# Six rooms instead of three for pairs of softmax rows and for their transposes, in an attention and feed-forward kernel on one core

## The chip, the cores and the metric

One NeuronCore of one Trainium2 chip runs the whole program. The metric is the device time of one execution in microseconds; the figure to predict is the median over runs of the changed kernel, where the kernel before has a median of 338.39 us over three runs.

## What is computed

A gated block on 1024 rows of x (4 sequences of 256, 256 channels) with 1024 rows of context. The attention mixes all 1024 queries with all 1024 keys, in 16 heads of 16 channels. Queries, keys, values and probabilities are rounded to quantised grids, and the feed-forward weights are looked up in a table of 16 values.

```
q = q16(layernorm(x) @ Wq + bq) ; k, v = q8(ctx @ Wkv + bkv)      per head, rounded to +-127 steps
p = softmax(q k^T) ; p = round(p / (max(p)/255)) * max(p)/255     per row of 1024 keys
x = x + tanh(g_xattn) * ((p v) @ Wp + bp)
h = silu(ln(x) @ lut[gate_idx]^T) * (ln(x) @ lut[up_idx]^T)       256 -> 688
x = x + tanh(g_ffn) * (h @ lut[down_idx]^T)                       688 -> 256
```

## The kernel before, in words

The rows are cut into 8 tiles of 128 queries. After a start of some 47 us (loads, projections, keys and values) one loop runs over 128 units, u = 16 t + h: tile t (0 to 7), head h (0 to 15). "Loop t" below means the 16 units of tile t. Every engine walks through the same units in an order written out by hand, each with its own body `beside(u)` for the other work of that unit:

- TensorE: `scores(u)` (L918) multiplies keys and queries of one head into one of the score banks S, 128 x 1024 floats. Until unit 34 (`TRIPLE`) there are two such banks, from then on three, and `scores` runs two units ahead: in unit u it issues `scores(u + 2)`. Then comes `times_v(u - 6)` (L941), probabilities times values, for the unit six back (`LAG`); in heads 2, 6, 8 and 13 (`LATE_PV`) it stands behind the unit's other work. `times_v` waits for the transposed probabilities of its pair. In the unit ahead of a transpose of O it also waits until ScalarE has copied oT (`OTR` = 7, so at head 8). `beside` adds, for the tiles before, the projection of the output (`project_o`, head 11, L966), gate and up (L973), down (L982), the query projection of a later tile (L882, head 12), and six small products that touch the array (`TOUCH`, L1040, in heads 0, 4 and 10).
- VectorE: `max_unit(u)` (L754) takes the row's extreme from the score bank, which is the bias of the exponential. After it, `beside` has the residual and its statistics (`residual`, L769 to L778) at head 12, behind `max_unit` of that head and in front of that of head 13, and small operations on queries.
- ScalarE: `exp_unit(u)` (L582) writes the row of probabilities, rounded to 16-bit integers, into a room of `probs`; two units (one pair, p = u // 2) share a room. Its first unit of a pair waits until the transpose that read this room earlier has landed (L579). `beside` has copies out of PSUM: gate and up after heads 4, 7 and 10 (L614, L616), oT after head 8 (L598), qz after head 13 (L556).
- SyncE issues the transfers, one queue for all of them: for each pair `transpose_probs(p)` (L293 to L298), a DMA transpose from the room in `probs` to a room in `probsT`. It waits for both exponentials of the pair and (L296) for the products with values of the pair three before, since those read the room in `probsT`. In each loop one transpose of queries (L290, behind the pair of heads 2 and 3) and one store of a finished tile (L316, before that pair, from loop 3 on) stand in the same queue.
- GpSimd quantises queries, multiplies gate by up, and runs the Newton steps of the second norm.

During units 2 to 31 the feed-forward weights are decoded beside the attention: `spread[0]` and `spread[1]` (22,016 bytes a partition each) hold the indices, VectorE marks places in them (`mark_places`, L745, 30 pieces), TensorE picks, ScalarE and GpSimd add up. The last mark stands in unit 30. After that nobody reads `spread`.

Rooms before: `NPAIR` = 3. Pair p uses room p % 3 of `probs` (all in `work`) and room p % 3 of `probsT` (in `work`, in `ctxT_sb`, in `zq_both`), each 4,096 bytes a partition; the profile tells the three transposes apart by the target. After the last unit a tail finishes the last two tiles (from about 302 us on).

Of the kernel before, what the change touches and what calls it, by code (L numbers as in the profile page):

```python
# [6 lines left out]
def gated_cross_attention_and_lut_ffn(  # L7
# [17 lines left out]
    fp32, fp16, bf16 = mybir.dt.float32, mybir.dt.float16, mybir.dt.bfloat16  # L25
    u16, i32 = mybir.dt.uint16, mybir.dt.int32
    ALU = mybir.AluOpType
    ACT = mybir.ActivationFunctionType
# [5 lines left out]
    KEYS = ctxT.shape[1]  # L34
    H = 16
    D = C // H
# [26 lines left out]
    NP = len(PIECES)  # L63
    PARTS = PG * CC * IR
    HOTS = 2
    NPAIR = 3
    DEC = 3
    TRIPLE = 2 * H + 2
# [7 lines left out]
    with ExitStack() as ctx:  # L76
# [6 lines left out]
        def sem(name):  # L83
            return ctx.enter_context(nc.semaphore(name))
# [13 lines left out]
        spread = [sb(f"spread{i}", [P, IC], bf16) for i in range(2)]  # L98
# [42 lines left out]
        zq_both = sb("zq_both", [P, 2, 2 * C], fp32)  # L141
# [33 lines left out]
        ebias = [sb(f"ebias{i}", [P, 1], fp32) for i in range(3)]  # L175

        work = sb("work", [P, 8, KEYS], u16)
        kparts = [work[:, 2 * b:2 * b + 2, :].rearrange("p a n -> p (a n)").bitcast(fp16).rearrange(
            "p (h j e d) -> p h j e d", h=H, j=2, e=4) for b in range(KB)]
        probs = [work[:, 2 * i:2 * i + 2, :] for i in range(NPAIR)]  # L180
        probsT = [a.rearrange("p (j b n) -> p j b n", j=2, b=BLK) for a in
                  (work[:, 6:8, :].rearrange("p a n -> p (a n)"), ctxT_sb[:, 1, :].bitcast(u16),
                   zq_both[:, :, :].rearrange("p a n -> p (a n)").bitcast(u16))]

        S = [pb(f"S{i}", [P, KEYS], fp32) for i in range(3)]
        A = pb("A", [P, 2 * C], fp32)
# [12 lines left out]
            yn_ready yT_ready yT_stored  # L199
            gate_up_ready gate_up_stored tanh_ready gated_ready h_ready down_ready res_ready stored""".split()  # L200
        s = {n: sem(n) for n in names}
        probsT_landed = [sem(f"probsT_landed{i}") for i in range(NPAIR)]
        qT_landed = [sem(f"qT_landed{i}") for i in range(2)]
        in_ctx = sem("in_ctx")
        in_idx = [sem(f"in_idx{m}") for m in range(MATS)]
# [30 lines left out]
        def score_buffer(u):  # L236
            return S[u % 2] if u < TRIPLE else S[(u - TRIPLE + 2) % 3]

        def buffer_before(u):

            if u < 2 or u == TRIPLE:
                return None
            return u - 2 if u < TRIPLE else u - 3

        def decode_bank(i):
            return S[2][:, (i % 2) * 2 * C:(i % 2 + 1) * 2 * C]
# [17 lines left out]
        @block.sync  # L264
        def _(sp):
            sp.dma_start(ctxT_sb[:, 0, :], ctxT[0:P, :]).then_inc(in_ctx, 16)
            sp.dma_start(ctxT_sb[:, 1, :], ctxT[P:C, :]).then_inc(in_ctx, 16)
            sp.dma_start(x_sb[:, 0, :], x[0:P, :]).then_inc(s["in_x0"], 16)
            sp.dma_start(idx_sb[0], idx[0, :, :]).then_inc(in_idx[0], 16)
            sp.dma_start(entry[:, :], lut.unsqueeze(0).broadcast_to([IR, VG, VP])).then_inc(s["in_entry"], 16)  # L270
            sp.dma_start(group_sb[:, :], group).then_inc(s["in_entry"], 16)
            sp.dma_start(x_sb[:, 1:NT, :], x.rearrange("(t p) c -> p t c", p=P)[:, 1:NT, :]).then_inc(s["in_x"], 16)
            for m in range(1, MATS):
                sp.dma_start(idx_sb[m], idx[m, :, :]).then_inc(in_idx[m], 16)

            def transpose_keys(b):
                sp.wait_ge(s["kparts_ready"], b + 1)
                sp.dma_start_transpose(keysT[:, :, b * P:(b + 1) * P].bitcast(u16),
                                       work[:, 2 * b:2 * b + 2, :].rearrange("p a n -> p (a n)")).then_inc(s["kT_landed"], 16)

            def transpose_v(m):
                sp.wait_ge(s["vint_ready"], V_ORDER.index(m) + 1)
                sp.dma_start_transpose(vint[:, :, m * P:(m + 1) * P].bitcast(u16),
                                       vTint[:, m, :].bitcast(u16)).then_inc(s["vint_landed"], 16)

            def transpose_q(n):
                sp.wait_ge(s["qparts_ready"], n + 1)
                if n >= 2:
                    sp.wait_ge(s["scores_ready"], (n - 1) * H)
                sp.dma_start_transpose(qT[n % 2][:, :, :].bitcast(u16),  # L290
                                       qparts[:, :, :, :, :].rearrange("p h r e d -> p (h r e d)").bitcast(u16)).then_inc(qT_landed[n % 2], 16)

            def transpose_probs(p):  # L293
                sp.wait_ge(s["probs_ready"], 2 * p + 2)
                if p >= NPAIR:
                    sp.wait_ge(s["pv_ready"], 2 * (p - NPAIR + 1))  # L296
                sp.dma_start_transpose(probsT[p % NPAIR].rearrange("p j b n -> p (j b) n"),
                                       probs[p % NPAIR].rearrange("p j n -> p (j n)")).then_inc(probsT_landed[p % NPAIR], 16)  # L298

            def keep_indices(m):  # L300
                sp.wait_ge(s["idx16_ready"], m + 1)
                sp.dma_start(idx_dram[m, :, :].rearrange("a b -> (a b)").rearrange("(p n) -> p n", p=P),
                             idx16[:, m, :]).then_inc(kept[m], 16)

            def spread_indices(m, c):

                sp.wait_ge(kept[m], 16)
                if m >= 2:
                    sp.wait_ge(s["hot_ready"], len([q for q in PIECES if q[0] <= m - 2]))
                cols = slice(0, HEAD_COLS[m]) if c == 0 else slice(HEAD_COLS[m], IC)  # L310
                sp.dma_start(spread[m % 2][:, cols], idx_dram[m, :, cols].unsqueeze(1).broadcast_to(
                    [IR, VG, cols.stop - cols.start])).then_inc(in_spread[m][c], 16)

            def store(t):
                sp.wait_ge(s["res_ready"], t + 1)
                sp.dma_start(out[t * P:(t + 1) * P, :], x_sb[:, t, :]).then_inc(s["stored"], 16)  # L316

            keep_indices(0)
            spread_indices(0, 0)
            keep_indices(1)  # L320
            keep_indices(2)
            for b in range(KB):
                transpose_keys(b)
            transpose_q(0)
            spread_indices(0, 1)
            for m in V_ORDER:
                transpose_v(m)
            for u in range(NU):
                t, h = divmod(u, H)
                if u % 2:  # L330
                    transpose_probs(u // 2)
                if u in SPREADS:
                    spread_indices(*SPREADS[u])
                n = queries_at(u - 8)
                if n is not None:
                    transpose_q(n)
                if t >= 3 and h == STORE:
                    store(t - 3)
            for t in range(NT - 3, NT):
                store(t)  # L340
            sp.wait_ge(s["stored"], 16 * NT)
# [171 lines left out]
        def _(act):  # L513
# [60 lines left out]
            def exp_unit(u):  # L574
                t, h = divmod(u, H)
                act.wait_ge(s["bias_ready"], u + 1)
                p, j = divmod(u, 2)
                if p >= NPAIR and j == 0:
                    act.wait_ge(probsT_landed[p % NPAIR], 16 * (p // NPAIR))  # L579
                if t >= 2 and h == 0:  # L580
                    act.wait_ge(s["o_step"], t - 1)
                nc.scalar.activation(probs[p % NPAIR][:, j, :], score_buffer(u)[:, :], ACT.Exp, bias=ebias[u % 3][:, :], scale=-1.0,  # L582
                                     accum_out=psum_of_exp[t % 2][:, h:h + 1]).then_inc(s["probs_ready"], 1)

            def store_parts(i):
# [255 lines left out]
        def _(pe):  # L841
# [80 lines left out]
            def times_v(u):  # L922
                t, h = divmod(u, H)
                p, j = divmod(u, 2)
                pe.wait_ge(probsT_landed[p % NPAIR], 16 * (p // NPAIR + 1))
                if u == 0:
                    pe.wait_ge(s["vint_landed"], 16 * CC)
                if h == 0 and t:
                    pe.wait_ge(s["onorm_ready"], t)

                tl, hl = divmod(u + LAG - 1, H)
                if u + LAG < NU:
                    n = queries_at(u + LAG - 1)
                    if n is not None:
                        pe.wait_ge(s["qz_ready"], n + 1)
                    if tl and hl == OTR:
                        pe.wait_ge(s["oT_stored"], tl)
                    if tl >= 2 and hl == YTR:
                        pe.wait_ge(s["yT_stored"], tl - 1)
                for i in range(BLK):  # L940
                    last = nc.tensor.matmul(O[:, h * D:(h + 1) * D], probsT[p % NPAIR][:, j, i, :].bitcast(fp16),  # L941
                                            vint[:, i, h * D:(h + 1) * D], start=(i == 0), stop=(i == BLK - 1))
                last.then_inc(s["pv_ready"], 1)

# [179 lines left out]
```

## Time and profile before

| what | us |
|---|---|
| median of three runs (338.03, 338.39, 341.05) | 338.39 |
| the profiled execution, its device time | 337.15 |
| its span, first to last instruction | 335.4 |
| busy in the span: TensorE / VectorE / ScalarE / GpSimd | 249.2 / 236.4 / 207.9 / 166.9 |

Times of rows are microseconds from the span's start. In a timeline row the figures are start, duration, engine and line, then operation, target <- source, the number of merged instructions, and in brackets how long the engine had stood idle before it and what ended that. A matmul's end is modelled. For a DMA on SPq the duration is that of the issue, not of the transfer. In a table of windows, the granted TensorE clock is a share of 2.4 GHz (1.00), so that 0.50 is 1.2 GHz.

### The profile page before, as it was taken

Reading aid. Unit: us, or ns where it says so; the run is one execution under the profiler, and the core shown is the slowest. Engines: PE = TensorE matmul, PEld = TensorE weight load, DVE = VectorE, ACT = ScalarE, POOL = GpSimd, SP = SyncE. Lnnn points to the kernel's source line nnn. Section 1 sums busy time; section 2 is a strip of 40 time slices with the busy share of each in tenths; the row PEclk is TensorE's granted clock in tenths of the full one; section 3 lists DMA queues with packets and bytes.
Section 4 is the critical chain, followed back from the end, with each engine's and each line's share of the span. In section 5 each row is a group of like instructions: output and inputs, shape, how many; then the busy total and the mean of one; then the engine's idle time right before and its main releaser. Section 6 shows DMA issues by size and latency. Waiting matters only on the chain. (4 is left out here: it accounts for less than half of the span.)

```text
span 335.4 us, 7192 instructions
## 1 busy us (share of the span) xinstructions
PE 249.2 (74%) x2672; PEld 172.3 (51%) x2672; DVE 236.4 (70%) x477; ACT 207.9 (62%) x386; POOL 166.9 (50%) x329
## 2 busy tenths in 40 slices
PE   7993037778136479698997799699699699887765
PEld 7651015455123246376565467367457457557664
DVE  2799456999426799788897698499499569770200
ACT  1345039756316476778796799589679569872212
POOL 1566801989408244782672384275365243343635
PEclk9998555655557557679999999999999879997979
DMA  7868999999979968869999999999999979985000
GB/s 282 281 205 211 201 220 184 199 195 179 221 141 215 184 126 127 127 119 165 175 201 181 184 174 194 178 165 190 197 140 190 215 133 200 171 155 113 2 16 16
DMA packets 166406, 56.79 MB, mean 169 GB/s; under 512 B 161378, under 2 KB 164580, under 8 KB 165604
## 3 DMA queue, kind: packets, MB, share of 16 engines
q1 hardware_dynamic: 164704, 55.15, 88.5%
q10 hardware_dynamic: 1668, 1.18, 1.1%
q8 instruction: 21, 0.34, 0.4%
q14 instruction: 13, 0.11, 0.1%
HBM read 13.85 MB, written 2.11 MB: 48 GB/s over the span
## 5 line engine op out<-in xcount | busy, mean ns | idle before, releaser
L582 ACT ACTIVATE work<-S,ebias 128x1024 uint16<-128x1024 f32 x128 | 141.9, 1111 | 78.6 <-DVE ctxT_sb L754 63.9
L754 DVE TENSOR_SCALAR_CACHE_REDUCE ctxT_sb<-S 128x1024 f16<-128x1024 f32 x128 | 152.7, 1218 | 33.6 <-PE S L918 33.1
L918 PE MATMUL S<-keysT,qT 64*128 64x512 f16 x256 | 56.9, 444 | 46.2 <-DMA qT<-qparts 29.1
L452 POOL TENSOR_TENSOR vT<-vT 128x256 f32<-128x256 f32 x24 | 17.5, 727 | 70.7 <-ACT vT L614 70.7
L918 PEld LDWEIGHTS S<-keysT,qT 64*128 64x128 f16 x256 | 12.4, 95 | 66.7 <-ACT work L582 24.0
L745 DVE TENSOR_SCALAR marks<-spread,group_sb 128x1280 bf16<-128x1280 bf16 (+3 forms) x60 | 34.5, 616 | 7.3 <-issue 4.8
L426 POOL TENSOR_TENSOR parts<-parts 128x160 f32<-128x160 f32 (+3 forms) x30 | 15.9, 530 | 29.9 <-ACT parts L591 29.8
L1001 PE MATMUL S<-pickers,marks 128*128 128x48 bf16 (+1 forms) x536 | 24.7, 207 | 4.8 <-DVE marks L745 3.5
L982 PE MATMUL B<-wd,vT 128*128 128x256 f32 x96 | 26.8, 406 | 1.4 <-POOL vT L456 0.7
L1001 PEld LDWEIGHTS S<-pickers,marks 128*128 128x128 bf16 (+1 forms) x536 | 21.9, 113 | 8.5 <-issue 4.2
L973 PE MATMUL B<-yT,wg 128*128 128x128 f32 x144 | 25.7, 302 | 0.2
L582 ACT ACTIVATION_READ_ACCUMULATOR work<-S,ebias 128x1 f32 x128 | 25.0, 195 | 0.0
L973 PE MATMUL B<-yT,wu 128*128 128x128 f32 x144 | 22.4, 279 | 0.0
L973 PEld LDWEIGHTS B<-yT,wg 128*128 128x128 f32 x144 | 19.2, 194 | 4.5 <-ACT yT L604 1.8
L941 PEld LDWEIGHTS A<-vint,ctxT_sb 128*128 128x128 f16 x336 | 11.9, 98 | 17.9 <-issue 14.4
L941 PE MATMUL A<-vint,ctxT_sb 128*128 128x16 f16 x336 | 15.2, 172 | 7.2 <-ACT oT L598 2.4
L941 PEld LDWEIGHTS A<-vint,zq_both 128*128 128x128 f16 x336 | 12.0, 98 | 16.1 <-issue 12.2
L941 PE MATMUL A<-vint,zq_both 128*128 128x16 f16 x336 | 15.1, 172 | 6.5 <-DMA zq_both<-work 3.0
L982 PEld LDWEIGHTS B<-wd,vT 128*128 128x128 f32 x96 | 16.8, 194 | 5.7 <-POOL vT L456 1.6
L941 PE MATMUL A<-vint,work 128*128 128x16 f16 x352 | 15.6, 171 | 5.5 <-ACT oT L598 3.6
L941 PEld LDWEIGHTS A<-vint,work 128*128 128x128 f16 x352 | 12.4, 97 | 13.9 <-issue 11.8
L973 PEld LDWEIGHTS B<-yT,wu 128*128 128x128 f32 x144 | 19.4, 196 | 0.0
(138 smaller groups left out, 420.5 us busy)
## 6 DMA issues: line engine op xcount, KB each, us to landing
spread<-idx_dram SPq DMA_DIRECT2D x2, 1472.0 KB, 10.1
spread<-idx_dram SPq DMA_DIRECT2D x2, 1376.0 KB, 9.7
spread<-idx_dram SPq DMA_DIRECT2D x2, 1280.0 KB, 8.7
idx_dram<-idx SPq DMA_DIRECT2D x3, 344.0 KB, 8.2
ctxT_sb<-ctxT SPq DMA_DIRECT2D x2, 512.0 KB, 4.3
out<-x_sb SPq DMA_DIRECT2D x8, 128.0 KB, 2.4
x_sb<-x SPq DMA_DIRECT2D x1, 896.0 KB, 13.0
wg<-idx SPq DMA_DIRECT2D x1, 688.0 KB, 7.2
```

The lines of the kernel that those rows point to most:

```text
L426: pool.tensor_tensor(part(0), part(0), part(1), ALU.add).then_inc(s["sum_step"], 1)
L452: pool.tensor_tensor(gu[:, 1, :], gu[:, 0, :], gu[:, 1, :], ALU.mult).then_inc(s["gated_ready"], 1)
L582: nc.scalar.activation(probs[p % NPAIR][:, j, :], score_buffer(u)[:, :], ACT.Exp, bias=ebias[u % 3][:, :], scale=-1.0, accum_out=psum_of_e ...
L745: last = nc.vector.tensor_scalar(target, source, group_sb[:, v:v + 1], None, ALU.is_equal)
L754: nc.vector.tensor_scalar(junk[:, u % 2, :], score_buffer(u)[:, :], math.log(PMAX), None, ALU.add, ALU.min, accum_out=ebias[u % 3][:, :]). ...
L918: last = nc.tensor.matmul(score_buffer(u)[:, c * HALF:(c + 1) * HALF], qT[t % 2][c * R:(c + 1) * R, h, :], keysT[c * R:(c + 1) * R, h, :], ...
L941: last = nc.tensor.matmul(O[:, h * D:(h + 1) * D], probsT[p % NPAIR][:, j, i, :].bitcast(fp16), vint[:, i, h * D:(h + 1) * D], start=(i == ...
L973: last = nc.tensor.matmul(bank[:, half + j * P:half + (j + 1) * P], w[:, k, c * P:(c + 1) * P], yT[:, k, :], start=(k == 0), stop=(k == CC ...
L982: last = nc.tensor.matmul(B[:, 0:C], hT[:, c * P:(c + 1) * P], wd[:, c, :], start=(c == 0), stop=(c == FCH - 1))
L1001: last = nc.tensor.matmul(target, hot[i % HOTS][v][:, first:first + rows], pickers[:, v, :, :], start=(v == 0), stop=(v == VP - 1))
```

## The change

From pair 17 on (unit 34, where the third score bank comes in as well) there are six rooms of each kind. The three new rooms of `probs` are slices of `spread[0]`, those of `probsT` slices of `spread[1]`. Pairs 17, 18, 19 take rooms 3, 4, 5, pair 20 takes room 0, and so on in turn. Each room of `probsT` has its semaphore, so there are six. The waits of ScalarE and SyncE now look at the pair that used the same room last. ScalarE waits once, in unit 34, until all marks have been made (the last reader of `spread`). Sizes, the order of every engine's instructions and all other work are as before.

```diff
-        probs = [work[:, 2 * i:2 * i + 2, :] for i in range(NPAIR)]
+        late_room = [[spread[i][:, 2 * j * KEYS:2 * (j + 1) * KEYS].bitcast(u16) for j in range(NPAIR)] for i in range(2)]
+        probs = [work[:, 2 * i:2 * i + 2, :] for i in range(NPAIR)] + \
+                [a.rearrange("p (j n) -> p j n", j=2) for a in late_room[0]]
...
-                   zq_both[:, :, :].rearrange("p a n -> p (a n)").bitcast(u16))]
+                   zq_both[:, :, :].rearrange("p a n -> p (a n)").bitcast(u16), *late_room[1])]
...
-        probsT_landed = [sem(f"probsT_landed{i}") for i in range(NPAIR)]
+        probsT_landed = [sem(f"probsT_landed{i}") for i in range(2 * NPAIR)]
...
+        DEEP = TRIPLE // 2
+        def pair_buffer(p):
+            return p % NPAIR if p < DEEP else (p - DEEP + NPAIR) % (2 * NPAIR)
+        def pair_turn(p):
+            return len([i for i in range(p) if pair_buffer(i) == pair_buffer(p)])
+        def pair_before(p):
+            return max([i for i in range(p) if pair_buffer(i) == pair_buffer(p)], default=None)
...
-                if p >= NPAIR:
-                    sp.wait_ge(s["pv_ready"], 2 * (p - NPAIR + 1))
-                sp.dma_start_transpose(probsT[p % NPAIR].rearrange("p j b n -> p (j b) n"),
-                                       probs[p % NPAIR].rearrange("p j n -> p (j n)")).then_inc(probsT_landed[p % NPAIR], 16)
+                i, before = pair_buffer(p), pair_before(p)
+                if before is not None:
+                    sp.wait_ge(s["pv_ready"], 2 * (before + 1))
+                sp.dma_start_transpose(probsT[i].rearrange("p j b n -> p (j b) n"),
+                                       probs[i].rearrange("p j n -> p (j n)")).then_inc(probsT_landed[i], 16)
...
-                if p >= NPAIR and j == 0:
-                    act.wait_ge(probsT_landed[p % NPAIR], 16 * (p // NPAIR))
+                if pair_turn(p) and j == 0:
+                    act.wait_ge(probsT_landed[pair_buffer(p)], 16 * pair_turn(p))
+                if u == TRIPLE:
+                    act.wait_ge(s["hot_ready"], NP)
...
-                pe.wait_ge(probsT_landed[p % NPAIR], 16 * (p // NPAIR + 1))
+                pe.wait_ge(probsT_landed[pair_buffer(p)], 16 * (pair_turn(p) + 1))
```

## Rows read from the trace of the kernel before

**Rows 1.** Busy time by engine, from head 10 of loop 2 to head 10 of loop 3

```profile
core 0: us, PE busy (x) PEld busy (x) DVE busy (x) ACT busy (x) POOL busy (x), PEclk, DMA share, GB/s
157.60:185.20 27.60, 23.47 (x257) 15.86 (x256) 23.08 (x45) 21.91 (x42) 13.61 (x26) 1.00 1.09 184
```

**Rows 2.** Waits of ScalarE between 147 and 303 us

```profile
ACT work L582 <- DMA zq_both<-work: 5.7, 2, 3.3
ACT work L582 <- DMA ctxT_sb<-work: 4.9, 4, 3.5
ACT work L582 <- DMA work<-work: 2.1, 2, 1.1
```

**Rows 3.** Timeline of ScalarE, exponential of head 10 in loops 3, 4, 5 and 6

```profile
185.19 1.11 ACT L582 ACTIVATE work<-S,ebias 128x1024 uint16<-128x1024 f32 x1 [2.42 <-DMA zq_both<-work]
212.59 1.11 ACT L582 ACTIVATE work<-S,ebias 128x1024 uint16<-128x1024 f32 x1 [3.48 <-DMA ctxT_sb<-work]
239.24 1.11 ACT L582 ACTIVATE work<-S,ebias 128x1024 uint16<-128x1024 f32 x1 [2.58 <-DVE ctxT_sb L754]
266.79 1.11 ACT L582 ACTIVATE work<-S,ebias 128x1024 uint16<-128x1024 f32 x1 [3.30 <-DMA zq_both<-work]
```

**Rows 4.** Timeline of TensorE and VectorE behind the landing in loop 5

```profile
239.20 0.36 PE L941 MATMUL A<-vint,work 128*128 128x16 f16 x8 [1.23 <-DMA work<-work]
240.50 0.39 PE L918 MATMUL S<-keysT,qT 64*128 64x512 f16 x2 [0.59 <-ACT work L582]
242.18 0.48 DVE L769 SCALAR_TENSOR_TENSOR x_sb<-B,tg,x_sb 128x256 f32<-128x256 f32 x1 [2.94 <-PE B L966]
...
250.03 0.36 PE L941 MATMUL A<-vint,work 128*128 128x16 f16 x8
250.67 0.39 PE L918 MATMUL S<-keysT,qT 64*128 64x512 f16 x2
```

**Rows 5.** Timeline of ScalarE, exponential of head 13 in loops 2, 3, 4, 5 and 6

```profile
163.01 1.11 ACT L582 ACTIVATE work<-S,ebias 128x1024 uint16<-128x1024 f32 x1 [0.80 <-DVE ctxT_sb L754]
190.60 1.11 ACT L582 ACTIVATE work<-S,ebias 128x1024 uint16<-128x1024 f32 x1 [1.09 <-DVE ctxT_sb L754]
218.00 1.11 ACT L582 ACTIVATE work<-S,ebias 128x1024 uint16<-128x1024 f32 x1 [1.09 <-DVE ctxT_sb L754]
244.65 1.11 ACT L582 ACTIVATE work<-S,ebias 128x1024 uint16<-128x1024 f32 x1 [1.09 <-DVE ctxT_sb L754]
273.38 1.11 ACT L582 ACTIVATE work<-S,ebias 128x1024 uint16<-128x1024 f32 x1 [2.28 <-DVE ctxT_sb L754]
```

**Rows 6.** SyncE's queue: pair of heads 0 and 1, loops 3 to 6; exponential, head 1

```profile
171.34 1.91 SPq L297 DMA_TRANSPOSE work<-work  x1
...
196.49 1.11 ACT L582 ACTIVATE work<-S,ebias 128x1024 uint16<-128x1024 f32 x1
...
197.72 2.42 SPq L297 DMA_TRANSPOSE zq_both<-work  x1
225.36 1.99 SPq L297 DMA_TRANSPOSE ctxT_sb<-work  x1
252.29 2.30 SPq L297 DMA_TRANSPOSE work<-work  x1
```

**Rows 7.** Waits of SyncE's queue between 147 and 303 us

```profile
SPq L296 <- PE A L941: 16.9, 12, 2.3
```

**Rows 8.** Timeline of ScalarE and TensorE around head 8 of loop 7

```profile
289.73 1.11 ACT L582 ACTIVATE work<-S,ebias 128x1024 uint16<-128x1024 f32 x1 [1.01 <-DMA work<-work]
291.34 0.34 PE L941 MATMUL A<-vint,work 128*128 128x16 f16 x8 [1.68 <-ACT oT L598]
```

**Rows 9.** TensorE's output projection in loops 5 and 6; a window around the latter

```profile
241.03 1.11 PE L966 MATMUL B<-wp_sb,oT 128*128 128x256 f32 x4
...
268.82 2.05 PE L966 MATMUL B<-wp_sb,oT 128*128 128x256 f32 x4
...
266.00:274.00 8.00, 6.99 (x52) 4.20 (x52) 2.99 (x11) 4.91 (x9) 1.92 (x4) 0.57 0.91 183
```

More of the change, by code:

```diff
@@ L577, in exp_unit @@
                 p, j = divmod(u, 2)
-                if p >= NPAIR and j == 0:
-                    act.wait_ge(probsT_landed[p % NPAIR], 16 * (p // NPAIR))
+                if pair_turn(p) and j == 0:
+                    act.wait_ge(probsT_landed[pair_buffer(p)], 16 * pair_turn(p))
+                if u == TRIPLE:
+                    act.wait_ge(s["hot_ready"], NP)
                 if t >= 2 and h == 0:
                     act.wait_ge(s["o_step"], t - 1)
-                nc.scalar.activation(probs[p % NPAIR][:, j, :], score_buffer(u)[:, :], ACT.Exp, bias=ebias[u % 3][:, :], scale=-1.0,
+                nc.scalar.activation(probs[pair_buffer(p)][:, j, :], score_buffer(u)[:, :], ACT.Exp, bias=ebias[u % 3][:, :], scale=-1.0,
                                      accum_out=psum_of_exp[t % 2][:, h:h + 1]).then_inc(s["probs_ready"], 1)
@@ L940, in times_v @@
                 for i in range(BLK):
-                    last = nc.tensor.matmul(O[:, h * D:(h + 1) * D], probsT[p % NPAIR][:, j, i, :].bitcast(fp16),
+                    last = nc.tensor.matmul(O[:, h * D:(h + 1) * D], probsT[pair_buffer(p)][:, j, i, :].bitcast(fp16),
                                             vint[:, i, h * D:(h + 1) * D], start=(i == 0), stop=(i == BLK - 1))
```

## The prediction

> **What bounds the kernel now.** I read the windows first. In a loop of the middle stage no engine is full: of 27.60 us TensorE is busy 23.47, VectorE 23.08, ScalarE 21.91, while the share of the DMA engines' time is 1.09 (packets overlap, so it may pass 1) [rows 1]. So either the transfers are at their limit or something waits for their latency. The table of waits comes next. ScalarE's exponentials wait for the landing of a transpose for 5.7 + 4.9 + 2.1 = 12.7 us [rows 2]. The timeline shows where: nearly all of it at head 10, once a loop, 2.42, 3.48, 2.58 and 3.30 us in loops 3 to 6 [rows 3]. The third of them is put down to VectorE in its row, but the transposed pair landed at that moment, as TensorE's row at 239.20 shows [rows 4], so it belongs here and makes the sum 15.3.
>
> Head 10 is the first unit of pair (10, 11), which with three rooms writes where pair (4, 5) stood. That landing is late because (0, 1), a store, (2, 3), the query transpose and (4, 5) stand back to back in SyncE's queue. But the same landing also holds TensorE: in unit 10 `times_v` of head 4 wants that pair, and it stood idle 1.23 us for it in loop 5 [rows 4]. So the stall has two gates, the room (ScalarE) and the data (TensorE), and the change opens only the first. I therefore follow the ring that closes once a loop and sum its legs.
>
> **The ring, leg by leg** (all from the start of the exponential of head 13).
> Leg A, head 13's exponential to the issue of pair (0, 1): 171.34 - 163.01 = 8.33, 197.72 - 190.60 = 7.12, 225.36 - 218.00 = 7.36, 252.29 - 244.65 = 7.64 for loops 3 to 6 [rows 5, 6].
> Leg B, that issue to the landing of pair (4, 5), which is head 10's start: 13.85, 14.87, 13.88, 14.50 [rows 3, 6].
> Leg C, landing to the exponential of head 13: 5.41, 5.41, 5.41, and 6.59 in loop 6 [rows 3, 5]. In it TensorE does head 4's product, the touch products, the scores of head 13, head 5's product, the projection of the output; VectorE does the residual, its statistics and the extreme of head 13.
> The four loops add up to 273.38 - 163.01 = 110.37 us.
>
> **What the change does to each leg.**
> Leg C loses ScalarE's part. Today TensorE may issue the scores of head 13 only when the exponential of head 10 is over (that bank), and this one starts with the landing. With six rooms it starts some 2.4 to 3.5 us earlier [rows 3], since its scores and its bias are there. Price: from the product to the scores 240.50 - 239.20 = 1.30 us with the wait; in unit 16, with the same touch products between and no wait, 250.67 - 250.03 = 0.64 [rows 4]. So 0.65 a loop (rounded). The projection follows directly, then the residual, which waited for it alone (2.94 us idle, at 242.18 [rows 4]), so the 0.65 passes on to head 13. ScalarE runs ahead at most up to head 12, because head 13's scores stand behind the waiting product in TensorE's order. Bounds: 0, if the scores were held by something else beside; 1.0, if the second short wait (scores of head 14) also counts. I take 0.65, four times 2.6.
>
> Leg A loses SyncE's waits for old products (L296): 16.9 us in 12 waits [rows 7]. Mostly they delay the pair of heads 12 and 13, and the queue passes the delay on to (14, 15) and (0, 1). The floor is the exponential of head 1: in loop 4 it starts at 196.49 and the issue follows 1.23 later, as soon as it is over [rows 6], so no wait is left in 7.12. With all four loops at 7.12 the gain is 1.21 + 0 + 0.24 + 0.52 = 1.97 us. Bounds: 0, if the issues ahead of it (about 2 us each [rows 6]) stay back to back for another reason; 1.97 at most, because VectorE's chain up to head 1 stays as it is.
>
> Leg B I leave alone: all its transfers are ready before their turn, so it is the queue's own time. Bounds: from four times the shortest, 13.85 (1.7 us less), to four times the longest, 14.87 (2.4 us more).
>
> Loop 2 has only leg C: 0.65. In loop 7, without a query transpose, the exponential of head 8 waits 1.01 us for pair (2, 3); behind it on ScalarE stands the copy of oT, and TensorE's product of head 2 waits 1.68 us for that copy [rows 8]. The room gone, the copy comes 1.0 us sooner, and the product, whose data landed at 289.7, can follow. 1.0, bounds 0 and 1.0 (other work of TensorE takes over at the latest when the data's own landing is the later one).
>
> The edits that cost: one wait of ScalarE for the marks in unit 34. The last mark stands in unit 30 on VectorE, in front of the extreme of unit 31, and unit 34's exponential waits for VectorE's unit 34 anyway, so it costs nothing. If it did not hide, it would delay one exponential once. Nothing else is added: 47 transposes of the same size, in the same order. Another address for a transfer is the one operation without a row. The three targets before, in three buffers, are issued in alike times (1.91 to 2.42 [rows 6]), so 0, bounds of a tenth of a microsecond a loop either way.
>
> **Sum.** 2.6 + 1.97 + 0.65 + 1.0 = 6.2 us. Loop 6 holds one more item: its leg C is 6.59 for 5.41, because the granted clock fell to 1.2 GHz there (0.57 over 8 us, and the output projection 2.05 for 1.11 us [rows 9]), right after TensorE's idle time ahead of the landing. Since the data's gate stays, I keep one such fall in the sum; without it 1.2 us more. The profiled execution took 337.15 (span 335.4 and 1.75 around it); the median is 338.39, 1.24 above. The stage before unit 34 and the tail are untouched, so I take the gain off the median: 338.39 - 6.2 = 332.2.
>
> **Rivals.**
> *The queue is the bound.* The DMA share of 1.09 [rows 1] speaks for it: if the engines are full all through the loop, an earlier issue only waits longer, leg B grows by what A and C give back, and only loop 7 keeps its 1.0: 337.4. Against it: leg A has no transfer as its limit in loop 4, where pair (0, 1) goes 1.23 after its exponential's start [rows 6], so the ring has a stretch in which transfers wait for engines. The Trainium skill, Perfetto Trace Analysis, section "What 'DMA-bound' means", has a form of this: the issuing engine's track is solid DMA slices, which are descriptor generation. By that rule, the trace agrees for leg B only.
>
> *The whole room wait comes back.* 15.3 us: 323.1. For it: ScalarE's waits are there in every loop. Against it: TensorE's idle 1.23 us for the same landing [rows 4]; the landing does not move with the rooms. Same skill page, section "Optimization Strategy": a bubble that repeats on the engine that should be saturated can mean too few buffers. By that rule the bubble goes whole; here the data's gate stands right behind the room's.
>
> *Slower: the clock.* ScalarE no longer paces TensorE, but the landing does, and TensorE's idle time ahead of it recurs in each loop. One fall of some 7 us (a mean of 0.57 over 8 us is 6.9 us at the lower level [rows 9]) cost 1.2 us in loop 6. One more fall in each of loops 3, 4, 5 and 7 costs 4.7: 336.9, still not slower. It turns when the lower level stays: TensorE's work in a loop, 23.5 us [rows 1], with the projection at 2.05 for 1.11 [rows 9] but smaller products growing less, is at least half as much again, 35 us in place of a loop of 26.4, so 0.35 us lost for each at the lower level. From 18 us on at 1.2 GHz the gain is gone; a whole loop more makes 341 to 342. Against it: in the loop of the windows the clock stayed at 2.4 GHz (1.00 [rows 1]) through the same kind of idle time.
>
> **Chances.** Forecast 0.70, queue 0.16, whole wait 0.05, clock 0.05, the rest 0.04 for something not seen. A measurement here tells about 1% (3.4 us) from no change. The forecast's own bounds (A and C at their low ends, or leg B at the long one) reach up to 336.5, and in a tenth of it I count the result as within 1%. Faster 0.76, same 0.19, slower 0.05. Range: low 328.5 (6.2 + 1.2 for the clock + 1.7 from leg B + a little), high 336.5.
>
> **What would show it.** Right: head 10's exponential in loops 3 to 6 starts without waiting for a landing, and ScalarE stands a little later, at head 13, waiting for VectorE instead. TensorE's wait for the transposed pair at head 4's product stays, at 1 to 2 us. From that product to head 13's exponential about 4.8 us in place of 5.41. L296's waits vanish from SyncE's list in the middle stage, and leg A is 7.1 in every loop; the four loops of the ring last 26.4 on average in place of 27.6. Before unit 34 nothing moves. Wrong: leg B longer than 14.9 in each loop (the queue), TensorE's wait for the landing gone as well (the whole wait comes back), or windows with a clock of 0.5 in loops 3 to 7 beyond the one of before.

## The result and the profile after

The changed kernel takes 325.6 us (median of four runs, 323.7 to 327.24) beside 338.72 for the kernel before: ratio 0.960, interval 0.953 to 0.967, 13.1 us less. I had forecast 332.2 with a range of 328.5 to 336.5, so the gain is twice the forecast's 6.2 and the time lies below the range. The profiled execution has a span of 323.5 us and a time of 325.28. Medians here are over all runs of a kernel, while a ratio can leave out a run that stood over 1.5% above the fastest of its kernel, so the two need not divide exactly.

The loop first. The columns are those of [rows 1], from head 10 of loop 2 to head 10 of loop 3:

```profile
155.60:180.10 24.50, 22.98 (x257) 15.75 (x254) 21.91 (x45) 21.64 (x42) 13.61 (x26) 1.00 1.04 181
```

24.5 us in place of 27.6, and TensorE is busy for 22.98 us of it. Waits of ScalarE between 141 and 291 us, which answer to [rows 2]:

```profile
ACT work L601 <- DVE ctxT_sb L773: 11.2, 9, 2.5
ACT spread L601 <- DVE ctxT_sb L773: 6.0, 8, 1.8
ACT yT L623 <- PE A L966: 1.8, 2, 1.0
ACT vT L633 <- PE B L992: 1.3, 1, 1.3
```

No wait for a landing is left. Timeline of ScalarE, the exponentials of head 10 in loops 4 and 5 and those of head 13 in loops 2 to 6, which answer to [rows 3, 5]:

```profile
161.71 1.11 ACT L601 ACTIVATE work<-S,ebias 128x1024 uint16<-128x1024 f32 x1 [1.79 <-DVE ctxT_sb L773]
...
186.26 1.11 ACT L601 ACTIVATE spread<-S,ebias 128x1024 uint16<-128x1024 f32 x1 [1.79 <-DVE ctxT_sb L773]
...
204.66 1.12 ACT L601 ACTIVATE spread<-S,ebias 128x1024 uint16<-128x1024 f32 x1
...
211.49 1.11 ACT L601 ACTIVATE work<-S,ebias 128x1024 uint16<-128x1024 f32 x1 [2.47 <-DVE ctxT_sb L773]
...
229.90 1.12 ACT L601 ACTIVATE work<-S,ebias 128x1024 uint16<-128x1024 f32 x1
...
236.05 1.11 ACT L601 ACTIVATE work<-S,ebias 128x1024 uint16<-128x1024 f32 x1 [1.79 <-DVE ctxT_sb L773]
...
260.60 1.11 ACT L601 ACTIVATE spread<-S,ebias 128x1024 uint16<-128x1024 f32 x1 [1.78 <-DVE ctxT_sb L773]
```

Head 10 starts at once, and the wait stands at head 13, for VectorE, as expected. But from one head 13 to the next it is 24.55, 25.23, 24.56 and 24.55 us, where I had forecast some 26.4. So a leg has shrunk that I had left alone. TensorE's waits for landings have shrunk too (table of waits, 141 to 291 us):

```profile
PE A L960 <- DMA zq_both<-work: 1.2, 2, 0.6
PE A L960 <- DMA ctxT_sb<-work: 0.5, 1, 0.5
```

1.7 us in all, where I had expected 1 to 2 us in each loop. The issues of loop 5 from pair (0, 1) on, in SyncE's queue (the last row holds pairs (4, 5) and (6, 7)):

```profile
218.62 1.93 SPq L314 DMA_TRANSPOSE zq_both<-work  x1
220.60 0.98 SPq L333 DMA_DIRECT2D out<-x_sb  x1
221.67 1.67 SPq L314 DMA_TRANSPOSE spread<-spread  x1
223.43 3.30 SPq L306 DMA_TRANSPOSE qT<-qparts  x1
226.83 3.87 SPq L314 DMA_TRANSPOSE spread<-spread  x2
```

Pair (4, 5) landed 4.0 us after its issue, so leg B is 226.83 + 4.0 - 218.62 = 12.2 us, where the shortest before was 13.85 [rows 3, 6]. What is different stands in the tile's view of the transposes between 145 and 300 us. First those through the new rooms, then those out of `work` (durations of the issue in ns, then issue to landing in us, shortest, median, longest):

```profile
L314 SPq DMA_TRANSPOSE spread<-spread x24: 1504/1734/3250, 145.3 to 283.7; - x24
DMA to landing us min/median/max: 3.7/4.2/5.6
...
L314 SPq DMA_TRANSPOSE work<-work x8: 1317/2094/2865, 155.7 to 287.8; - x8
...
DMA to landing us min/median/max: 4.3/4.5/7.7
```

The same transfer, 128 x 2048 elements of two bytes, takes 3.7 us at best through the new rooms and 4.3 through the old. Of the kernel before, the same view gives 4.3/4.7/6.3 for the transposes into `zq_both`. So the new rooms are not like the old ones.

### The profile page after: what moved, and what is told of

The parts are those of the page before. It is cut to its first block and busy times, and to the rows that moved or that the text cites. A ratio compares the mean times of both kernels' runs of the same rounds, so it can differ in the third digit from the quotient of the medians.

```text
span 323.5 us, 7187 instructions
## 1 busy us (share of the span) xinstructions
PE 248.7 (77%) x2672; PEld 172.7 (53%) x2672; DVE 236.2 (73%) x477; ACT 207.1 (64%) x386; POOL 166.6 (51%) x329
## 3 DMA queue, kind: packets, MB, share of 16 engines
HBM read 13.85 MB, written 2.11 MB: 49 GB/s over the span
## 5 line engine op out<-in xcount | busy, mean ns | idle before, releaser
L601 ACT ACTIVATE work<-S,ebias 128x1024 uint16<-128x1024 f32 x80 | 88.7, 1111 | 59.9 <-DVE ctxT_sb L773 59.2
L601 ACT ACTIVATE spread<-S,ebias 128x1024 uint16<-128x1024 f32 x48 | 53.1, 1110 | 6.3 <-DVE ctxT_sb L773 6.0
L469 POOL TENSOR_TENSOR vT<-vT 128x256 f32<-128x256 f32 x24 | 17.4, 727 | 57.0 <-ACT vT L633 57.0
L1001 PE MATMUL B<-wd,vT 128*128 128x256 f32 x96 | 27.5, 414 | 1.3 <-POOL vT L473 0.7
L960 PEld LDWEIGHTS A<-vint,spread 128*128 128x128 f16 x384 | 13.3, 96 | 13.9 <-issue 13.2
L960 PE MATMUL A<-vint,spread 128*128 128x16 f16 x384 | 16.7, 171 | 4.5 <-ACT oT L617 2.4
L454 POOL TENSOR_SCALAR nt<-rs,var 128x1 f32<-128x1 f32 x24 | 8.2, 340 | 20.2 <-DVE rs L801 18.4
L473 POOL TENSOR_TENSOR vT<-vT 128x256 f32<-128x256 f32 x24 | 17.4, 724 | 2.0
L610 ACT COPY parts<-S 128x480 f32<-128x480 f32 (+3 forms) x30 | 15.2, 507 | 2.7 <-POOL wg L445 1.7
L806 DVE SCALAR_TENSOR_TENSOR x_sb<-B,tg2h,x_sb 128x256 f32<-128x256 f32 x8 | 3.9, 481 | 17.8 <-PE B L1001 17.8
```

Of the source, the lines that this page charges most:

```text
L469: pool.tensor_tensor(gu[:, 1, :], gu[:, 0, :], gu[:, 1, :], ALU.mult).then_inc(s["gated_ready"], 1)
L473: pool.tensor_tensor(h, h, gu[:, 1, :], ALU.mult).then_inc(s["h_ready"], 1)
L601: nc.scalar.activation(probs[pair_buffer(p)][:, j, :], score_buffer(u)[:, :], ACT.Exp, bias=ebias[u % 3][:, :], scale=-1.0, accum_out=psum ...
L610: nc.scalar.copy(parts[i % 2][0:rows, :, 0:cols], decode_bank(i)[0:rows, 0:3 * PARTS].rearrange("p (e c) -> p e c", e=3)[:, :, 0:cols]).th ...
L960: last = nc.tensor.matmul(O[:, h * D:(h + 1) * D], probsT[pair_buffer(p)][:, j, i, :].bitcast(fp16), vint[:, i, h * D:(h + 1) * D], start= ...
L1001: last = nc.tensor.matmul(B[:, 0:C], hT[:, c * P:(c + 1) * P], wd[:, c, :], start=(c == 0), stop=(c == FCH - 1))
```

## The experiments

Two theories. "Depth": the gain is the number of rooms, and my terms for it were too small. "Address": the new rooms are quicker because of where they begin. The build puts `work` at byte 206,304 of a partition, which is 32 short of a multiple of 256 (so 96 more than a multiple of 128), and `spread[0]` and `spread[1]` at 45,312 and 67,328, both multiples of 256. No run shows these bytes themselves, but the distances between them follow from the sizes of the tensors in the kernel, in steps of 32 bytes. Every room is 4,096 bytes long, so all rooms in one buffer have one remainder. The medians of before beside which the kernels below were timed are 338.6 to 339.7 us.

**Three rooms, at the new place.** From pair 17 on only the rooms in the index buffers are used:

```diff
-            return p % NPAIR if p < DEEP else (p - DEEP + NPAIR) % (2 * NPAIR)
+            return p % NPAIR if p < DEEP else NPAIR + (p - DEEP) % NPAIR
```

> Three rooms of each kind as before, but from pair 17 on all three lie in the index buffers. Theory 'depth' (the gain is the number of rooms): no gain, 337 to 340 us, head 10 still waits some 3 us a loop. Theory 'address' (a transpose whose rooms lie in the index buffers takes some 0.5 us less of the queue than one out of the buffer work, whose rows begin 32 bytes off a multiple of 64): 328 to 332 us, the landings of pairs in a backlog 1.8 to 2.1 us apart in place of 2.4, leg B about 12 us in place of 13.9 to 14.9.

324.24 us, ratio 0.956 (0.949 to 0.962): as fast as six rooms or a little faster, and faster than the 328 to 332 expected of the address. Landings, same view:

```profile
DMA to landing us min/median/max: 3.6/4.0/6.3
```

Depth alone can't be it. The new place alone, with three rooms, brings all of it.

**Six rooms, shifted by 32 bytes.** The reverse: the depth without the address.

```diff
-        late_room = [[spread[i][:, 2 * j * KEYS:2 * (j + 1) * KEYS].bitcast(u16) for j in range(NPAIR)] for i in range(2)]
+        late_room = [[spread[i][:, 16 + 2 * j * KEYS:16 + 2 * (j + 1) * KEYS].bitcast(u16) for j in range(NPAIR)] for i in range(2)]
```

> The changed kernel with the six new rooms moved by 32 bytes, so that they begin 32 bytes off a multiple of 64 as those in work do. Depth: 325.6 us as the change, leg B 12.2 to 13.3 us. Address: the part that I forecast and no more, 331 to 333 us, leg B back at 13.3 or over in every loop.

330.6 us, ratio 0.965 (0.952 to 0.978). The median is just under the 331 to 333 of the address theory. One of the four runs took 325.14, which pulls the ratio down and makes the interval wide; the other three took 329.99 to 331.94. Leg B is 13.4 to 14.5 us, as the address theory expected. Landings through the new rooms:

```profile
DMA to landing us min/median/max: 4.3/4.7/5.9
```

**The old kernel with 32 unused bytes ahead of `work`**, and the changed kernel with the same:

```diff
+        sb("pad", [P, 8], fp32)
         work = sb("work", [P, 8, KEYS], u16)
```

> The kernel before with 32 unused bytes ahead of work, so that its rows begin at a multiple of 64 (and of 128); three rooms. Depth: 337 to 340 us. Address: 326 to 332 us, since all 64 pairs and the four key transposes become shorter by 0.5 us and the landings of the early stage come sooner too.

322.92 us, ratio 0.951 (0.943 to 0.958), faster than the 326 to 332 expected. One line with no work in it gains more than the change. Landings into `zq_both`, 145 to 300 us:

```profile
L298 SPq DMA_TRANSPOSE zq_both<-work x16: 1562/1674/2322, 145.5 to 284.5; - x16
DMA to landing us min/median/max: 3.7/4.1/5.6
```

> The changed kernel with the same 32 unused bytes ahead of work, so that all six rooms begin at a multiple of 64. Depth: 325.6 us, no change. Address: 321 to 324.5 us, and loop 4, the one with three old rooms between heads 0 and 5, as short as the others (24.5 us between the exponentials of head 13, now 25.2).

322.33 us, ratio 0.949 (0.942 to 0.956); one of the four runs took 355.41, and it is the profiled one, so loop 4 is read from a later profile of the same kernel (timed again below): 24.6 us from head 13 to head 13, as short as the others.

**Source or target.** Only the new rooms that are read (`spread[0]`), then only those that are written (`spread[1]`), moved by 32 bytes:

```diff
-        late_room = [[spread[i][:, 2 * j * KEYS:2 * (j + 1) * KEYS].bitcast(u16) for j in range(NPAIR)] for i in range(2)]
+        late_room = [[spread[i][:, 16 * (i == 0) + 2 * j * KEYS:16 * (i == 0) + 2 * (j + 1) * KEYS].bitcast(u16) for j in range(NPAIR)] for i in range(2)]
```

> The changed kernel with only the three new rooms of probs (what the transposes read) moved by 32 bytes; the new rooms of probsT stay at a multiple of 64. Address in the source: as with both moved, 330 to 332 us, landings in a backlog 2.4 us apart. Address in the target: 325.6 us as the change. For the source speaks that before the change the transposes into work (32 bytes off) and into ctxT_sb and zq_both (multiples of 64) had the same shortest time from issue to landing, 4.3 us, and all came out of work.

331.22 us, ratio 0.978 (0.968 to 0.988), as expected of the source. Landings through the new rooms:

```profile
DMA to landing us min/median/max: 4.3/4.6/6.2
```

> The changed kernel with only the three new rooms of probsT (what the transposes write) moved by 32 bytes. Address in the source: 325.6 us, as the change, landings out of the new rooms 1.8 to 2.1 us apart. Address in the target: 330 to 332 us.

328.45 us, ratio 0.965 (0.957 to 0.974), runs from 325.57 to 329.38: between the two outcomes. So it was timed again, beside the change itself:

> The same kernel as e6_target_shifted, timed again beside the change: 325 to 326 us if only the source counts, 328 to 329 us if the target's 32 bytes cost half as much again as nothing.

> The changed kernel itself, timed beside the run before: 325 to 326 us.

327.16 us (ratio 0.965, 0.960 to 0.970) and 326.7 us (0.964, 0.960 to 0.969): both above the 325 to 326 expected, and the same. The landings of the former:

```profile
DMA to landing us min/median/max: 3.6/4.1/5.9
```

It is the source; moving the target made no difference that shows. The kernel before held the hint: its three targets have different remainders to 128 (96, 0 and 64), alike latencies and one source.

**Which remainder.** The padding of 32 bytes puts `work` at a multiple of 256. One of 64 bytes puts it 32 bytes past such a multiple; one of 96 bytes (`[P, 24]` in the line below) puts it 64 past one:

```diff
+        sb("pad", [P, 16], fp32)
         work = sb("work", [P, 8, KEYS], u16)
```

> Control: the kernel before with 64 unused bytes ahead of work, so that it moves but stays 32 bytes off a multiple of 64. Address modulo 64: 338 to 340 us, no change. If it were the move as such (another place in the buffer): 322 to 325 us.

339.39 us, ratio 0.999 (0.994 to 1.003). Moving the buffer does nothing in itself.

> The kernel before with 96 unused bytes ahead of work: a multiple of 64, but 64 off a multiple of 128. If a multiple of 64 is enough: 322 to 324 us, as with 32 unused bytes. If it must be a multiple of 128: 338 to 340 us.

339.4 us, ratio 1.003 (0.998 to 1.007): a multiple of 64 is not enough. Landings into `zq_both`:

```profile
L298 SPq DMA_TRANSPOSE zq_both<-work x15: 1317/2072/3502, 147.6 to 290.8; - x15
DMA to landing us min/median/max: 4.3/4.8/6.2
```

Inside one profile, the three new rooms of `probs` 0, 64 and 96 bytes past a multiple of 256:

```diff
-        late_room = [[spread[i][:, 2 * j * KEYS:2 * (j + 1) * KEYS].bitcast(u16) for j in range(NPAIR)] for i in range(2)]
+        late_room = [[spread[i][:, (1 - i) * (0, 32, 48)[j] + 2 * j * KEYS:(1 - i) * (0, 32, 48)[j] + 2 * (j + 1) * KEYS].bitcast(u16) for j in range(NPAIR)] for i in range(2)]
```

> The changed kernel, the three new rooms of probs 0, 64 and 96 bytes off a multiple of 128. If the source must begin at a multiple of 128: the shortest time from issue to landing is 3.7 us for the first and 4.3 us for the two others. If only a step of 64 counts: 3.7, 3.7 and 4.3.

From each room, in that order, the transpose that landed soonest after its issue (pairs issued at 146.8, 209.6 and 192.9 us; each answer holds one transfer):

```profile
DMA to landing us min/median/max: 3.9/3.9/3.9
...
DMA to landing us min/median/max: 4.3/4.3/4.3
...
DMA to landing us min/median/max: 4.4/4.4/4.4
```

326.75 us in its one run.

**128 or 256.** The runs so far read as if a source had to begin at a multiple of 128. They don't show that: every source that was fast stands at a multiple of 256, the slow ones stand 32, 64, 96 and 224 past one, and no room of a pair was placed at 128. But another transfer starts there. The query transpose has the same size, and its source `qparts` begins 144,000 bytes behind `spread[0]`, which is 128 past a multiple of 256. In the change's profile:

```profile
L306 SPq DMA_TRANSPOSE qT<-qparts x8: 1871/3236/3458, 40.7 to 247.6; - x8
...
DMA to landing us min/median/max: 4.3/5.3/6.2
```

Its shortest time is 4.3 to 4.4 us in all 17 profiles, also in those in which the pairs take 3.6 to 3.9. It always had another transfer ahead of it. Ahead of the one at 90 to 100 us, a transpose landed 1.9 to 2.05 us after its issue, and it took 4.33 to 4.38 us in every profile; pairs with a transpose ahead that landed 1.8 to 2.1 us after their issue took 3.74 us at best out of a fast source and 4.23 out of a slow one. So the query transpose behaves like a slow one, and a multiple of 256 fits all rows while one of 128 doesn't. No run moved a pair's room, or `qparts`, by 128 bytes, so this stays open.

**My terms by themselves.** With the new rooms shifted, so that all transposes are alike, only one of the two waits is relaxed. SyncE's alone (ScalarE keeps waiting for the pair three before), then ScalarE's alone:

```diff
+                if p >= DEEP and j == 0:
+                    act.wait_ge(probsT_landed[pair_buffer(p - NPAIR)], 16 * (pair_turn(p - NPAIR) + 1))
```

> Six rooms, the new ones 32 bytes off (slow transposes as before), and ScalarE still waits for the landing of the pair three before; only SyncE's waits are relaxed. By my terms only leg A gains: 1.97 us, 336.5 to 338 us beside a before of 339, leg A 7.1 in every loop, leg C 5.41. If the two waits were worth little apart: 339.

332.22 us, ratio 0.980 (0.977 to 0.984), 6.4 us less than its before of 338.58, where 336.5 to 338 were expected.

```diff
+                if p >= DEEP:
+                    sp.wait_ge(s["pv_ready"], 2 * (p - NPAIR + 1))
```

> Six rooms, the new ones 32 bytes off, and SyncE still waits for the products of the pair three before; only ScalarE's wait is relaxed. By my terms leg C, loop 2 and loop 7 gain: 4.25 us, 334 to 336 us; leg C 4.8, leg A up to 8.3 as before.

335.4 us, ratio 0.990 (0.986 to 0.994), 3.2 us less.

**Three or six, all at multiples of 256**, the two padded kernels again, five rounds each on one chip:

> Six rooms, all at multiples of 128, timed beside the next one. If the loop is no longer bound by the transposes, three and six rooms take the same time, 322 to 323 us, with 24.55 us a loop in both; if depth still pays, this is faster by 1 us or more.

> Three rooms, all at multiples of 128, the second timing of the same kernel: 322.5 to 323.5 us, with loops of 24.55 us.

322.04 and 321.83 us, ratios 0.951 (0.947 to 0.955) and 0.949 (0.945 to 0.953); the second is a little under what was expected. With a fast source the extra rooms are worth nothing that shows. Windows of the one with three rooms, two loops:

```profile
155.00:179.60 24.60, 23.06 (x255) 15.81 (x255) 22.00 (x45) 21.28 (x42) 13.67 (x26) 1.00 1.04 193
179.60:204.20 24.60, 23.14 (x256) 15.83 (x255) 22.00 (x45) 21.73 (x41) 13.68 (x26) 1.00 0.99 194
```

## Why the prediction was wrong, point by point

The legs of the profiled executions, summed over loops 3 to 6 (A: head 13's exponential to the issue of pair (0, 1); B: to the landing of pair (4, 5), issue plus time to landing; C: to head 13 of the next loop). Landings are taken themselves here, not by head 10's start, so B of before is 0.3 shorter than in the prediction and C as much longer. The last row is the second profile of that kernel:

| kernel | A | B | C | sum |
|---|---|---|---|---|
| before | 30.5 | 56.8 | 23.2 | 110.4 |
| the change | 28.5 | 50.0 | 20.4 | 98.9 |
| six rooms, source and target shifted | 28.8 | 55.4 | 20.9 | 105.0 |
| six rooms, source shifted | 28.6 | 54.9 | 20.7 | 104.1 |
| SyncE's wait alone relaxed, shifted | 28.7 | 53.8 | 22.1 | 104.5 |
| ScalarE's wait alone relaxed, shifted | 30.2 | 56.9 | 21.5 | 108.6 |
| three rooms, padded by 32 | 28.6 | 47.2 | 22.7 | 98.5 |

**The step that failed is leg B**, "the queue's own time", which I left alone with bounds of 1.7 us less to 2.4 more, and with it the sentence on the address: I took 0 for it, a tenth of a microsecond a loop either way, because three targets had alike times. They did; but all three transposes had the same source, and the source was what changed. Leg B fell by 56.8 - 50.0 = 6.8 us, of which some 5 are the address (54.9 or 55.4 with the source shifted) and 1.4 to 1.9 the rooms. In whole times: 338.6 to 339.7 before, 330.6 and 331.2 with six rooms whose source is shifted, 325.6 and 326.7 with the source at a multiple of 256. So of 13.1 us some 8 are the rooms and some 5 the address.

**"All its transfers are ready before their turn" was true of leg B, and yet SyncE's waits reach into it.** They stand ahead of it: the kernel before, loop 4, issued pair (14, 15) only 2.05 us before (0, 1):

```profile
195.67 1.74 SPq L297 DMA_TRANSPOSE ctxT_sb<-work  x1
197.72 2.42 SPq L297 DMA_TRANSPOSE zq_both<-work  x1
```

With SyncE's wait relaxed it is 3.12 us in this loop (3.0 to 3.2 in all four), so more of that transfer is over when leg B begins, and leg B is 13.33 for 14.79. The same holds over loops 3 to 6 of all seven kernels that transpose out of slow sources in all rooms: in the seven loops in which (14, 15) went out 1.9 to 2.4 us ahead, leg B is 14.4 to 15.5 us; in the 21 others, with 2.5 us or more, it is 13.1 to 14.0, but for two (14.3 and 14.5, both loop 6 with six rooms). The prediction booked these waits in leg A alone.

**The size of the rooms' part.** About 8.5 us measured (339.1 to 330.6, 339.7 to 331.2) for 6.2 forecast; that alone would have been inside the range. Its parts were off in both directions. SyncE's wait alone gave 6.4 us for my 1.97. Leg A came out as worked out, 28.7 for 28.5 = four times 7.12, 1.8 less; but leg B fell by 3.0 as well, in the way just told, and the fall of the clock in loop 6, 1.2 us, didn't come in that execution. ScalarE's wait alone gave 3.2 for my 4.25. The two don't add up: 6.4 + 3.2 is 9.6, and together they gave 8.5. The 0.65 for loop 2 doesn't show: from head 13 to head 13 it takes 29.75 us before, 29.63 with the change, and 30.10 and 29.58 with six rooms and the source shifted.

**Leg C** was right where the landing still sets the end: 4.84 us in loops 3 to 5 of both kernels with six rooms and the source shifted, and in loop 4 of the change, for 5.49 before by this reckoning; I had said 0.65 less. In the other loops of the change it is 5.1 to 5.3, because the pair has landed before TensorE comes to it. In loop 5 pair (4, 5) landed at 230.8 and TensorE used it after

```profile
231.26 0.36 PE L960 MATMUL A<-vint,spread 128*128 128x16 f16 x8
...
231.90 0.39 PE L937 MATMUL S<-keysT,qT 64*128 64x512 f16 x2
```

with no idle time, and with 0.64 us from product to scores, for 1.30 in [rows 4].

**Leg A** is 7.1 in every loop, as forecast, and SyncE's waits for products are gone from the list but one of 1.7 us, against 16.9 in 12 waits [rows 7].

**Loop 7.** 23.84 us from head 13 to head 13 in all three shifted kernels with ScalarE's wait relaxed (24.96 before), 1.1 for my 1.0. In the change's own profile it is 25.93, and 25.97 in its second one: there the granted clock fell to 1.2 GHz (0.51 over 3 us). The window, and a product of the down projection:

```profile
263.00:266.00 3.00, 3.00 (x23) 1.73 (x21) 1.82 (x5) 2.74 (x6) 2.18 (x5) 0.51 1.20 270
...
263.06 2.04 PE L1001 MATMUL B<-wd,vT 128*128 128x256 f32 x4
```

The product took 2.04 us for 1.13 at 2.4 GHz. I had kept one fall in loop 6; it is there with six rooms and the source shifted (leg C 6.35 and 6.18 us), but in the change it came later, behind idle time of 0.99 and 0.59 us of TensorE. So of the 11.9 us between the spans of before and after loops 3 to 6 give 11.5 and the start up to unit 32 gives 1.2, while loop 7 takes 1.0 back. The rival of the clock that stays low did not come.

**The other rivals.** "The whole room wait comes back", 323.1 us, was nearest in microseconds and wrong in its mechanism: with six rooms and a shifted source no wait of ScalarE for a landing is left either, and 330.6 us come out, so the two gates stood as described. My sign for this rival, that TensorE's wait for the landing goes as well, was no good: in the change it nearly went (1.7 us in all), because the landing came sooner, while with the source shifted 4.3 us of it are left. The Trainium skill's sentence on repeating bubbles (Perfetto Trace Analysis, section "Optimization Strategy") would have sent one to more rooms; the padded kernel shows a second cure of the same bubble, a shorter transfer, and the better one here. "The queue is the bound" was wrong as a forecast but pointed at the right resource: the queue's own time was the largest leg and the one that fell most.

**Before unit 34** the code is the same, and the exponential of unit 32 starts at 138.0 in the change's profile, at 139.2 before. Other kernels with the same code there have 138.6 to 140.0, so most of this is scatter, and some 1 us of each comparison of single profiles may be.

## What to carry to other kernels

A change that adds buffers also adds addresses: before taking a transfer's time over to new buffers, compare the remainders of source and target apart, and look for an existing pair that differs in only one of them. When a leg of a ring is "the resource's own time", ask what would shorten it before leaving it out of the sum; here 32 unused bytes in front of one buffer (322.9 and 321.8 us) beat three more rooms of each kind (325.6). And where two changes came in one diff, test each with the other held still: six rooms at the old remainder and three at the new one told more than any view of the changed kernel. A rule read off such runs reaches only as far as the addresses tried: nothing here was moved by 128 bytes.

## What the runs showed of the hardware

A DMA transpose of 128 x 2048 two-byte elements from SBUF to SBUF took 3.6 to 3.9 us from issue to landing, at best in each room, when its source began at a multiple of 256 bytes in the partition, and 4.2 to 4.4 when it began 32, 64, 96 or 224 bytes past one. Whether 128 past one is fast was not tried with pairs; the query transposes, which stand there, took 4.3 us or more. The issue in SyncE's queue was shorter too: a median of 1.73 us against 2.09 in the change's own rows. The target's remainder made no difference that shows: 0, 32 or 64 past a multiple of 128 with a fast source, 0, 32, 64 or 96 with a slow one. The Trainium skill (DMA: Bandwidth & Descriptors, section "DMA Transpose (X-bar)") asks for an alignment of 32 bytes; all kernels here keep that, those with 4.3 us too. Other sizes were not compared.

The extra rooms make no difference that shows once the source is fast (322.04 against 321.83). In the profile with three rooms the loop of 24.6 us has TensorE busy 23.1, and no wait of TensorE for a landing is in the list. The padded kernel with three rooms is the simplest of those that beat the change and, with the padded kernel with six, the fastest that was run.
